# Two-layer decoder on one core: second norm joined with the products behind it, weight folds inside the expert stage, turned context rows loaded for every element

### What is the reference?

```python
# layer 0: attention, context attention, then the experts:
x = _layernorm(x + _L0_ffn_ref(x, ...))            # "norm2"
# layer 1, attention
latent_kv = (x @ Wk + x @ Wv) @ W_down_kv          # 128 wide
q, k, v = x @ Wq, latent_kv @ W_up_k, latent_kv @ W_up_v
x = _layernorm(x + attention(q, k, v) @ Wo)        # "norm3"
# layer 1, context attention
q = x @ Wq.T + bq; k = ctx @ Wk.T + bk; v = ctx @ Wv.T + bv
attn = softmax(q @ k.T * 64 ** -0.5, axis=1)       # over the queries, so a row's shares don't sum to 1
x = _layernorm(x + (attn @ v) @ Wo.T + bo)
# layer 1, 8-bit product
x = _layernorm(x + fp8_gemm(x, kernel))
```

### What does the change do?

The sum of the two weights is turned inside the expert stage (one column block at each of four late tiles), and its four products with the down weight stand around the last expert layer. One block, `second_norm_stage`, makes the expert rows, norm, turns, latents, queries, keys and values; its norm is one scaled activation on ScalarE with a centre from GpSimd, and VectorE keeps the values. The second context stage loads all eight elements turned, the first two of them under the products before it. The row sums are made for all 128 partitions, as four groups of 32 that each add up a part of the rows, and the value bias, divided by 32, enters the output product as one more matmul; GpSimd no longer adds it.

```diff
...
-def context_columns(name, qT, aT_out, scale, phase, rowsum, qbk, rows_landed, beside):
+def context_columns(name, qT, aT_out, scale, phase, sums_out, qbk, rows_landed, beside):
...
-    ct = [sb(f"{name}_ct{i}", [P, C, S], F32, phase) for i in range(2)]
+    ct = turned_ahead
...
-    one = sb(name + "_one", [P, 1], F32, phase)
+    one = sb(name + "_one", [P, HD], F32, phase)
...
-                sp.dma_start(ct[b % 2][:, :, :], turned_rows[b]).then_inc(came[b % 2], 16)
+                load_turned(sp, b)
...
-            def turn(b, js):
-                for j in js if b < TURNED else ():
...
-                    for c in range(C):
-                        mm = nc.tensor.transpose(ps[:, n % RING, c * P:c * P + keys(j)],
-                                                 raw[b % RAWS][0:keys(j), j, c * P:(c + 1) * P],
-                                                 ident[0:keys(j), 0:keys(j)])
-                    mm.then_inc(turned, 1)
             def scores(b):
                 if b >= 1:
                     pe.wait_ge(shifted, 2 * b)
-                if b >= TURNED:
-                    pe.wait_ge(came[b % 2], 16 * (b // 2))
+                pe.wait_ge(came[b % 2], 16 * (b // 2 + 1))
                 for i, rows_, j0, j1 in PARTS:
                     for j in range(j0, j1):
...
             def value(b, c):
                 if c == 0:
                     pe.wait_ge(even, b + 1)
-                    if b >= TURNED:
-                        pe.wait_ge(landed[b % RAWS], 32 * (b // RAWS + 1))
+                    pe.wait_ge(landed[b % RAWS], 32 * (b // RAWS + 1))
...
                     for j in range(KT):
-                        mm = nc.tensor.matmul(ps[0:T, 5, 0:1], pT[0:keys(j), b % 2, j, :], one[0:keys(j), :],
-                                              start=j == 0, stop=j == KT - 1, skip_group_check=True)
+                        group = j % HPC
+                        mm = nc.tensor.matmul(ps[group * HD:(group + 1) * HD, 5, 0:T], one[0:keys(j), :],
+                                              pT[0:keys(j), b % 2, j, :], start=j < HPC, stop=j + HPC >= KT,
+                                              skip_group_check=True)
                     mm.then_inc(summed, 1)
-            turn(0, range(KT))
             scores(0)
-            turn(1, range(KT))
...
-            keep(0, range(KT))
             expo(0)
-            keep(1, range(KT))
...
-            for b in range(EARLY):
-                pool.wait_ge(counted, b + 1)
-                pool.wait_ge(residual, b + 1)
-                add_values_bias(b)
...
                 dve.wait_ge(summed, b + 1)
-                nc.vector.tensor_copy(rowsum[:, b:b + 1], ps[0:T, 5, 0:1]).then_inc(counted, 1)
+                nc.vector.tensor_copy(sums_out[:, b * T:(b + 1) * T], ps[:, 5, 0:T]).then_inc(counted, 1)
...
-            keep(0, range(KT))
             shift(0)
             share(0)
-            keep(1, range(KT))
...
+sT = sb_at("l1_sT", [P, C, D], xT_at)
+wd = Pair(*(sb_at("l1_wd_" + half, [P, C, LAT], prep_at + 4 * C * LAT * i, FR) for i, half in enumerate(("hi", "lo"))))
...
-                to, src = bvo[:], bank
+                nc.scalar.activation(bvo[:], bank, ACT.Identity, scale=1.0 / HD).then_inc(fold_kept, 1)
+                continue
...
+SUM_AT = {unit_at[MT - 5 + c, 1]: c for c in range(C)}
...
+        def turn_sum(c):
+            if c == 0:
+                pe.wait_ge(summed, 1)
+            else:
+                pe.wait_ge(sum_kept, c)
+            for k in range(C):
+                mm = nc.tensor.transpose(ps[:, 5, k * P:(k + 1) * P], rk[:, k, c * P:(c + 1) * P], ident[:, :])
+            mm.then_inc(sum_turned, 1)
+        def fold_down(m):
+            if m == 0:
+                pe.wait_ge(sum_kept, C)
+            emit_products(nc.tensor, ps[:, 5, m * LAT:(m + 1) * LAT], [(sT[:, k, m * P:(m + 1) * P], rd[:, k, :])
+                                                                       for k in range(C)])
...
+            if n in SUM_AT:
+                turn_sum(SUM_AT[n])
+            if n == len(units) - 1:
+                fold_down(0)
             layer(n)
...
+        fold_down(1)
+        fold_down(2)
         pe.wait_ge(counted, C * MT)
         for c in range(C):
-            mm = nc.tensor.transpose(ps[0:MT, 5, c * P:(c + 1) * P], vT[:, c, :], ident[:, :])
+            mm = nc.tensor.transpose(ps[0:MT, 3, c * P:(c + 1) * P], vT[:, c, :], ident[:, :])
         mm.then_inc(v_flip, 1)
+        fold_down(3)
...
+                if n in SUM_AT:
+                    c = SUM_AT[n]
+                    act.wait_ge(gated, UNDER_SUM)
+                    act.wait_ge(sum_turned, c + 1)
+                    nc.scalar.activation(sT[:, c, :], ps[:, 5, :], ACT.Identity).then_inc(sum_kept, 1)
...
-norm_stage("norm2", lambda pe, bank, b: emit_products(pe, bank, [
-    (chosen_tile[:, b * T:(b + 1) * T], Vn.hi[:, :]), (chosen_tile[:, b * T:(b + 1) * T], Vn.lo[:, :])]), x,
-    sync=attention_loads, side=turn_weight(rk, sT) + [
-        tile_job([(sT[:, k, m * P:(m + 1) * P], rd[:, k, :]) for k in range(C)], wd[:, m, :], cols=LAT)
-        for m in range(C)])
 ph.close()
-free_semaphores()
...
-rowsum = sb("rowsum", [T, B], F32, late)
+sumsT = sb("x1_sums", [P, N], F32, late)
...
-def add_values_bias(b):
-    if b >= 2:
-        nc.gpsimd.wait_ge(values_bias, b - 1)
-    nc.gpsimd.tensor_scalar(z[:, b % 2, :], bvo[0:T, :], rowsum[:, b:b + 1], None, ALU.mult).then_inc(weighted, 1)
-    nc.gpsimd.wait_ge(weighted, b + 1)
-    nc.gpsimd.tensor_tensor(x[0:T, b, :], z[:, b % 2, :], x[0:T, b, :], ALU.add).then_inc(values_bias, 1)
...
-product_stage("lat", project(wd, xT, latT, mc=1) + project(pq, xT, qf, scale=scale1))
-product_stage("up", fjobs(project(pu, latT, xT, kc=1), kf) + value_jobs(latT, pw, v, kc=1))
+def second_norm_stage():
...
+    SLOTS_ = [[] for _b in range(C)] + [[("lat", 0), ("q", 0, 0)]] + [[("q", m, 0)] for m in range(1, C)]
+    FINISH = ([("lat", 1)] + [u for m in range(C) for u in (("k", m, 0), ("v", m))]
+              + [("q", m, 1) for m in range(C)] + [u for m in range(C) for u in (("k", m, 1), ("v", B // 2 + m))])
+    order = [u for jobs_ in SLOTS_ for u in jobs_] + FINISH
...
+        @block.tensor
+        def _(pe):
+            def row(b):
+                if b >= 3:
+                    pe.wait_ge(added, b - 2)
+                emit_products(nc.tensor, row_bank(b), [(chosen_tile[:, b * T:(b + 1) * T], Vn.hi[:, :]),
+                                                       (chosen_tile[:, b * T:(b + 1) * T], Vn.lo[:, :])]).then_inc(made, 1)
+            def flips(b):
+                pe.wait_ge(normed, b + 1)
+                if b >= 2:
+                    pe.wait_ge(lo_done, b - 1)
+                for c in range(C):
+                    mm = nc.tensor.transpose(flip_bank(b)[:, c, :], x[0:T, b, c * P:(c + 1) * P], ident[0:T, 0:T])
+                mm.then_inc(flipped, 1)
...
+            def latent(h):
+                u = ("lat", h)
+                bank_free(u)
+                pe.wait_ge(wd_lo, 1)
+                pe.wait_ge(lo_done, B // 2 * (h + 1))
+                products = []
+                for k in range(C):
+                    products += times(wd[:, k, :], xT[:, k, half_of(h)])
+                emit_products(nc.tensor, job_view(u), products).then_inc(job_made, 1)
...
+            def key_and_value(m, h):
+                u = ("k", m, h)
+                bank_free(u)
+                pe.wait_ge(by_dve, DVES[at["lat", h]])
+                emit_products(nc.tensor, job_view(u), times(pu[:, 0, m * P:(m + 1) * P], latT[:, 0, half_of(h)])
+                              ).then_inc(job_made, 1)
+                b = B // 2 * h + m
+                u = ("v", b)
+                bank_free(u)
+                emit_products(nc.tensor, job_view(u), times(latT[:, 0, b * T:(b + 1) * T], pw[:, 0, :])
+                              ).then_inc(job_made, 1)
+            for b in range(4):
+                row(b)
+            for b in range(B):
+                flips(b)
+                if b + 4 < B:
+                    row(b + 4)
+                if b < C:
+                    continue
+                if b == C:
+                    latent(0)
+                    query(0, 0)
+                else:
+                    query(b - C, 0)
+            latent(1)
+            for m in range(C):
+                key_and_value(m, 0)
+            for m in range(C):
+                query(m, 1)
+            for m in range(C):
+                key_and_value(m, 1)
...
+            def norm(b):
+                act.wait_ge(rooted, 3 * b + 3)
+                nc.scalar.activation(x[0:T, b, :], x[0:T, b, :], ACT.Identity, bias=centre[:, b:b + 1],
+                                     scale=rstd[0:T, b:b + 1]).then_inc(normed, 1)
+            nc.scalar.activation(wd.hi[:, :, :].rearrange("p c l -> p (c l)"), ps[:, 5, :], ACT.Identity).then_inc(wd_hi, 1)
+            norm(0)
+            for b in range(B):
```

(124 more changed lines are left out.)

59 lines of the change are left out of this document (added).

### What did one profiled run look like?

One profiled execution on the slowest core, in us unless ns is written; L12 is line 12 of the kernel. 1 busy time (PEld: TensorE's weight loads), 2 busy tenths in 40 slices (PEclk: granted clock), 3 DMA queues, 4 the chain that ended last, 5 costly groups with the idle time before them and its releaser, 6 DMA issues. The chain is left out here.

```text
span 1069.7 us, 19297 instructions
## 1 busy us (share of the span) xinstructions
PE 966.8 (90%) x7844; PEld 765.2 (72%) x7844; DVE 413.8 (39%) x946; ACT 306.8 (29%) x822; POOL 201.9 (19%) x285
## 2 busy tenths in 40 slices
PE   4989999989999889999999999998799888999772
PEld 4886665668886344479999999968665477999320
DVE  3683443213332451001212232271267512556565
ACT  3322222132220120122232242222676422221253
POOL 4252000000000224000000010020365203222465
PEclk9999999999999969999999999958899988999895
DMA  9966000154723516259998888210400004670001
GB/s 263 381 226 211 2 2 1 40 194 156 261 112 140 184 30 213 80 218 384 369 357 280 276 278 275 78 51 1 125 24 2 2 1 166 238 262 1 1 16 46
DMA packets 72169, 159.07 MB, mean 149 GB/s; under 512 B 4100, under 2 KB 5653, under 8 KB 70289
## 3 DMA queue, kind: packets, MB, share of 16 engines
q1 hardware_dynamic: 69760, 153.59, 41.6%
q0 software_dynamic: 2320, 4.25, 1.2%
HBM read 125.85 MB, written 31.97 MB: 148 GB/s over the span
## 5 line engine op out<-in xcount | busy, mean ns | idle before, releaser
L1914 PE MATMUL ps<-ffn_h,ffn_w 128*128 128x128 f32 x1280 | 149.0, 275 | 0.0
L1914 PEld LDWEIGHTS ps<-ffn_h,ffn_w 128*128 128x128 f32 x1280 | 145.8, 192 | 0.0
L1914 PE MATMUL ps<-ffn_xh,ffn_w 128*128 128x128 f32 x640 | 74.9, 275 | 0.3 <-ACT ffn_xh L1941 0.3
L1914 PEld LDWEIGHTS ps<-ffn_xh,ffn_w 128*128 128x128 f32 x640 | 73.1, 192 | 0.9 <-issue 0.9
L1992 DVE TENSOR_SCALAR ffn_h<-ps,tile_bias 128x128 f32<-128x128 f32 x80 | 22.5, 344 | 120.6 <-PE ps L1914 120.6
L463 POOL TENSOR_SCALAR rstd<-mean_var 100x1 f32<-100x1 f32 x16 | 6.0, 374 | 229.4 <-DVE mean_var L423 229.4
L1346 PE MATMUL ps<-x_qT,ctx_ct 128*128 128x100 f32 (+1 forms) x384 | 44.8, 279 | 0.0
L2008 DVE SCALAR_TENSOR_TENSOR ffn_y<-ps,tile_bias,ffn_gate_row 128x128 f32<-128x128 f32 x80 | 22.6, 344 | 57.1 <-PE ps L1914 57.1
L1955 ACT ACTIVATE ffn_y<-ffn_y 128x128 f32<-128x128 f32 x80 | 23.8, 298 | 73.0 <-DVE ffn_y L2008 73.0
L2403 POOL TENSOR_TENSOR att_e<-att_e,decay 100x400 f32<-100x400 f32 x32 | 32.7, 1033 | 60.0 <-DVE att_e L2252 60.0
L1346 PEld LDWEIGHTS ps<-x_qT,ctx_ct 128*128 128x128 f32 (+1 forms) x384 | 43.7, 192 | 0.0
(11 more groups left out here) (423 smaller groups left out, 1924.2 us busy)
## 6 DMA issues: line engine op xcount, KB each, us to landing
ffn_w<-in_L_ffn_w_dram SPq DMA_DIRECT2D x60, 1024.0 KB, 6.4
shelf<-in_ctx_dram SPq DMA_DIRECT2D x12, 1280.0 KB
expert_rows<-nothing SPq DMA_DIRECT2D x1, 14820.0 KB, 50.1
context_turned<-ctx_ct SPq DMA_DIRECT2D x8, 1444.0 KB, 11.9
ctx_ct<-context_turned SPq DMA_DIRECT2D x6, 1444.0 KB, 6.1
ctx_lent<-in_ctx_dram SPq DMA_DIRECT2D x4, 1280.0 KB
rows_own<-expert_rows SPq DMA_DIRECT2D x8, 260.0 KB, 3.0
x_wo<-in_L_xattn_Wo_dram SPq DMA_DIRECT2D x1, 2048.0 KB, 7.7
```

The costliest lines, as they stand in the source:

```text
L1914: mm = nc.tensor.matmul(acc(n)[:, m, :], w[:, n % SLOTS, k, m * P:(m + 1) * P], into[l][:, i % 2, k, :], start=k == 0, stop=k == C - 1, sk ...
```

### What were the times without the change?

| what | number |
|---|---|
| three runs | 1068.14 us median (1062.79 to 1070.57) |
| profiled execution | 1071.49 us, span 1069.7 us |
| tensor engine (PE) busy | 966.8 us, 90% of the span |
| VectorE (DVE), ScalarE (ACT), GpSimd (POOL) busy | 413.8, 306.8, 201.9 us |
| 692 to 727 us (norm2) | PE busy 27.93, DVE 22.89 of 35 us, granted clock 0.60 |
| 727 to 752 us (latents, queries) | PE busy 24.65 of 25 us, clock 0.88 |
| 878 to 905 us (start of the second context stage) | PE busy 21.77 of 27 us, clock 0.91 |
| 940 to 990 us (its steady part) | PE busy 50.00, DVE 29.08 of 50 us, clock 1.00 |
| 910 to 940 us | transfers 263 GB/s, DMA share 0.74 |
| 1000 to 1070 us (end stage) | PE busy 37.56, DVE 43.80, POOL 43.11 of 70 us, clock 0.76 |
| VectorE in a norm, for one element | addition 0.69, statistics 0.69 and 0.18, low half 0.56 us |
| attention, 32 matmuls of 32 columns of weights, from 845.04 us | 0.87 us |
| scores of one element in the second context stage | 5.37 us, 48 matmuls |
| matmul of 400 columns in the latent products | 0.33 us apart up to 732.5 us, 0.18 us apart after |

### What was predicted before the run?

The tensor engine was taken to bound the kernel almost everywhere the change acts, elsewhere block boundaries or chains over other engines. Gains of 10 + 11.4 + 5 + 1 = 27 us gave 1041 us, range 1031 to 1052 us.

### Faster or slower?

Run time went down by 2.8%.

The changed kernel took 1038.70 us (median of 4 runs, 1034.7 to 1042.3), the kernel before 1069.36 us (median of 4, 1062.79 to 1072.99): a ratio of 0.9719 with a 95% interval of 0.9682 to 0.9756, 30.7 us by the medians. The profiled execution took 1039.95 us with a span of 1038.2 us, 31.5 us under the span of before.

| stretch | before | after | difference |
|---|---|---|---|
| start of the program to first row product of the norm | 696.8 | 698.2 | +1.4 |
| first row product to first score of the attention | 67.2 | 53.2 | -14.0 |
| attention with its norm | 98.7 | 97.4 | -1.4 |
| products before the second context stage | 24.7 | 26.0 | +1.3 |
| its first matmul to its first value product | 22.7 | 11.1 | -11.6 |

What follows compares the result with a forecast made beforehand.

Steps and rivals of the forecast that it cites:

- Behind the experts: Experts to second attention: with folds gone and VectorE pacing the norm, attention starts at 754 instead of 763.9, 10 us earlier.
- Start of the second context stage: Second context stage: with loaded rows scores begin at once, value products near 898.6 instead of 910.0, 11.4 us earlier.
- The rival: Second context stage: loads miss the shorter period, elements take some 15 us, adding about 28, near 1077 us; slower chance 0.03.
- Row sums: Second context stage: sums of 1.14 us per element become 32-column products, saving about 0.65 us for each of eight, 5 us.
- End stage: End: removing GpSimd's two late bias updates gives about 2 us, the extra product takes back 1, leaving 1 us.

### Why was the prediction right, and where its terms were not?

The forecast was 1041 us, 27 us less than before, as the sum of four gains: 10 us behind the experts, 11.4 at the start of the second context stage, 5 for the row sums and 1 in the end stage. Measured were 1038.7 us, 30.7 us less. **The main cause is work taken off the tensor engine in two stretches, the weight folds in the norm behind the experts and the turns at the start of the second context stage, without a longer wait in its place.** In the first stretch the engine was busy 61.5 us before and 47.2 after, and idle 5.7 and 5.9; in the second busy 18.5 and 10.7, and idle 4.1 and 0.4. The parts are independent of each other. With only the folds moved into the experts and the one fused block the kernel took 1055.8 us, 13.3 us under the 1069.1 us of before; with the turned rows loaded ahead alone 1058.7 us, 10.4 us less; with the new row sums and bias product alone 1064.6 us, 4.5 us less. Together that is 28.2 us of the 30.7, and the rest is within the scatter of the runs.

- **Behind the experts: predicted 10 us, measured 11.3.** From the first row product of the norm to the attention it took 67.2 us before and 53.2 us after, and the weight folds cost 2.65 us in the experts (3.3 were predicted). The attention itself started 12.6 us earlier, but about 1.2 of that arose ahead of the experts, where nothing was changed. The mechanism held: products of the first four elements run while VectorE and ScalarE still norm the others. Two of its sizes were off and offset each other, which is luck: the first four elements were to be ready 17 us after the first row product and the products behind them to take 36 us; measured were 14.5 and 38.7. With the folds moved alone, the kernel took 1066.5 us (ratio 0.998, interval 0.9955 to 1.001) and the stretch 61.4 us, 12.4 of them idle for the tensor engine; with the fused block but the products behind all the turns, the stretch was 57.8 us. So the folds are worth 5.7 us (before what they cost), one block for three with the norm on ScalarE 3.6, and the overlap itself 4.6, each to about 1 us. The folds also ran at different clock levels: by the starts that follow them they took 11.4 us in the norm before, where the granted clock was 0.56, and 5.3 us in the experts.
- **Start of the second context stage: predicted 11.4 us, measured 11.6.** The first value product came 22.7 us behind the first matmul and now comes 11.1 us behind it, with the loads alone as well as in the whole change. The turns of the first two elements and their copies by ScalarE and VectorE stood ahead of it; some 1.9 us of the gain is the clock, as the second scores took 7.25 us before, partly at the lower level, and 5.39 after. The forecast's own working was a little off: its two parts, 5.3 us of scores and 5.4 of softmax, make 10.7 us, and it used 11.3. The two loads of 1.4 MB run under the products ahead of the stage. The rival, loads too late for a shorter period, did not occur: none of the eight elements waited for a load, and they kept a period of 11.2 us.
- **Row sums: predicted 5 us, measured 3.0.** This term was sized wrong. I took 0.65 us for each element from 32 small matmuls in 0.87 us; the twelve here take 0.54 us and the step 0.47 us instead of 1.00, and some 0.1 us comes back in the value products next to them (5.45 us from start to start instead of 5.36). The period went from 11.57 to 11.16 us. The twelve sums into four groups of 32 columns do overlap: in the trace after the change the first four start within 0.02 us, and the twelve take 0.54 us, while 48 value matmuls of the same 100 columns take 5.5, that is 1.4 us for twelve. The Trainium skill says so in "TensorE: Matmul & The Clock Gate", section "Why this matters for your kernels": matmuls with outputs in separate 32-partition slices run at the same time; the trace agrees, with these starts.
- **End stage: predicted 1 us, measured 4.2.** This step failed. I took 2 us for GpSimd, freed of two late bias updates, less 1 us for the extra product. Both sizes were about right: without the product the first turn comes 2.1 us earlier than before (12.3 us into the stage against 14.4), with it 0.8 us earlier (13.6). What I left out is the clock. Before, the tensor engine idled 3.91 us ahead of the first turn and 1.95 us ahead of the third, and both elements then ran at the lower level, 8.5 and 8.1 us instead of 6.65. With the product these waits are 0.51 and 1.10 us and all six elements take 6.65 us. With the product alone left out of the changed kernel, one of them fell to the lower level again (8.3 us) and in that trace the stage took 73.2 us instead of 72.6. Over all traces, the first six elements held two, two, two, one and one at the lower level in the five kernels without the product and none in the three with it. The level is not settled by the product alone: one of those five, with the early loads alone, has the end stage of before, and it took 74.8 us there instead of 76.8.

These two misses had opposite signs (2 us too much for the row sums, 3 too little for the end stage), and that helped the sum by luck.

### What carries over to other kernels?

Before moving work off a busy engine, ask what paces the stage without it: the folds alone gave some 3 us (5.7 less the 2.65 that they cost), and the products that filled the chain behind them, and the fewer blocks, brought the other 8. It paid, too, to move work from a stretch at the lower clock level into one at the higher: the same folds took 11.4 us in the one and 5.3 in the other. A tensor that an earlier stage has stored in the wanted layout is worth loading for the first elements too, when the loads can run under products that need no transfers. And in a stage where the tensor engine waits for others, a small product in the wait can cost little: here it delayed the first turn by 1.3 us, and in the one trace without it an element at the lower level lost 1.7 us.

### What was not expected of the hardware?

- An engine that the profile shows as busy is not always at the higher clock. This answer gives the stretch of the norm before the change (length, busy time of PE, PEld, DVE, ACT and POOL, granted clock, DMA share, GB/s):

```profile
697.00:726.00 29.00, 26.14 (x96) 18.07 (x95) 21.08 (x44) 7.54 (x16) 7.63 (x16) 0.56 0.13 47
```

  Busy for 26.14 of 29 us, with row products from 20 partitions, transposes and the folds, and yet a mean clock near the lower level (0.50); the latent products that follow started at the lower level too and ran at the higher one from 732.8. After the change the granted clock is 0.61 from 698 to 712.5 with 11.1 of 14.5 us busy, and 0.92 from there to 750. The Trainium skill says in "TensorE: Matmul & The Clock Gate", "Part 1: The HAM clock gate", that the clock follows how busy the array has recently been. The end stage agrees in part: the elements at the lower level all stood behind waits of 1.95 us or more, though most waits of 1.96 us did not lower it. In this stretch the busy time of the profile did not tell the level.
- The products ahead of the second context stage took 24.4 to 24.7 us in the four traces with the old row sums and 25.9 to 26.0 us in the four with the new ones, though nothing of them was changed. The matmuls show why: 17 or 18 of them ran at the lower level (0.33 us apart) in the traces with the new sums, 8 or 9 in those with the old. The loads under them are not the reason: with the loads alone it was 24.4 us. What decides it was not tried, and stays open; it hides 1.3 us of the gain of the new sums.
